# A sixteen-batch cross-attention layer whose last batch ends in another order

## The edit

The output product of the last batch alone is made in four parts: the part of group 0 is put behind the transposes of group 2, that of group 1 behind the transposes of group 3, that of group 2 behind the gate of the batch before, that of group 3 last. It gathers in the two banks of the logits. In every batch the gate now reads transposes of the raw rows of x1; the mean over the model width is taken out of the gate's weights once, at the beginning, and the row's rstd is multiplied onto the scores when they are copied out. In every batch GpSimd adds the output bias to the residual rows ahead of time, and VectorE's second addition goes. For the last batch the sums of group 3 come ahead of the low part of group 1, and the gate and the normalised rows of the batch before are moved within the last rounds.

```diff
...
-        rstd_x1 = sb("rstd_second", [P, TT])
+        rstd_x1 = [sb(f"rstd_second{n}", [P, TT]) for n in range(2)]
...
+        xres_ready = sem("xres_ready")
+        out = {k: x1_done if k == "y" else sem("out_" + k) for k in kinds}
...
-                if b.real():
+                if b.real() and not (kind == "y" and final(b)):
                     return kind, b, part
...
+        def final(b):
+            return isinstance(b.n, int) and b.n == B - 1
+
+        def output_at(b, bank, t):
+
+            return sim_ps[t][:, 0:D] if final(b) else bank[:, t * D:(t + 1) * D]
...
+            def output(b, bank, first, last_group):
+
+                pe.wait_ge(o_hi, nth(b, last_group))
+                pe.wait_ge(o_lo, nth(b, last_group))
+                for t in range(TT):
+                    rows = slice(t * P, (t + 1) * P)
+                    for m in range(2 * first, 2 * last_group):
+                        last = mm3(output_at(b, bank, t), (oth[:, m, rows], otl[:, m, rows]),
+                                   (wo[0][:, m, :], wo[1][:, m, :]), m == 0, m == MI - 1)
+                return last
...
                 elif kind == "y":
-                    pe.wait_ge(o_hi, nth(b, GROUPS))
-                    pe.wait_ge(o_lo, nth(b, GROUPS))
                     if not b.at_least(1):
                         pe.wait_ge(w_lo, len(PIECES))
-                    for t in range(TT):
-                        rows = slice(t * P, (t + 1) * P)
-                        for m in range(MI):
-                            last = mm3(bank[:, t * D:(t + 1) * D], (oth[:, m, rows], otl[:, m, rows]),
-                                       (wo[0][:, m, :], wo[1][:, m, :]), m == 0, m == MI - 1)
+                    if final(b):
+                        output(b, bank, 2, 3)
+                    last = output(b, bank, 3 if final(b) else 0, GROUPS)
                 elif kind == "x1t":
-                    pe.wait_ge(xn1_done, b.n + 1)
+                    pe.wait_ge(x1_done, b.n + 1)
                     for t in range(TT):
                         for k in range(KD):
                             last = nc.tensor.transpose(bank[:, k * S + t * P:k * S + (t + 1) * P],
-                                                       xn1[p][:, t, k * P:(k + 1) * P], ident[:, :])
+                                                       x1[p][:, t, k * P:(k + 1) * P], ident[:, :])
                 else:
                     pe.wait_ge(out["x1t"], b.n + 1)
+                    if not b.at_least(1):
+                        pe.wait_ge(centred, 5)
                     for t in range(TT):
                         for k in range(KD):
                             last = nc.tensor.matmul(bank[:, t * E:(t + 1) * E], x1t[:, k, t * P:(t + 1) * P],
...
+                if g == 1 and not b.at_least(1):
+                    pe.wait_ge(centred, 5)
...
             def block_of(beta):
                 for g in range(GROUPS):
                     (b, g1), (b2, g2) = groups(beta, g)
+                    ending = final(beta.shift(-1))
+                    if ending and g >= 2:
+                        if g == 2:
+                            job(beta, 3, 2)
+                            job(beta, 2, 0)
+                        continue
+                    if not beta.at_least(1) and beta.at_least(0) and g == 0:
+                        pe.wait_ge(small_in, 32)
+                        for k in range(KD):
+                            last = nc.tensor.matmul(pv_ps[1][:, 0:E], average[:, :], wgt[:, k, :], start=k == 0, stop=k == KD - 1)
+                        last.then_inc(mean_made, 1)
                     if b.real():
                         sim(b, g1)
                     ahead = jobs_ahead(beta, g)
...
                         job(beta, g, n)
                     if b2.real():
                         transposes(b2, g2)
+                    if ending:
+                        if g == 0:
+                            pe.wait_ge(biased, 2 * nth(beta, 0))
+                        output(beta.shift(-1), None, g, g + 1)
                     for n in jobs(beta, g)[ahead:]:
                         job(beta, g, n)
                     if b2.real():
...
+                if which == 1 and b.at_least(2):
+                    pool.wait_ge(out["gate"], b.n - 1)
+                nc.gpsimd.tensor_tensor((rstd_x[b.par], rstd_x1[b.par])[which][:, :], var[which][:, :], neghalf[:, :],
...
+            def add_output_bias(b):
+                if not b.at_least(1):
+                    pool.wait_ge(small_in, 32)
+                pool.wait_ge(xres_in[b.par], 16 * (b.turn + 1))
+                nc.gpsimd.tensor_tensor(xres[b.par][:, :, :], xres[b.par][:, :, :],
+                                        bout[:, :].unsqueeze(1).to_broadcast([P, TT, D]), ALU.add).then_inc(xres_ready, 1)
...
                     if g == 2 and beta.shift(-1).real():
                         rsqrt(1, beta.shift(-1))
+                    if b.real() and g == (2 if final(b) else 3):
+                        add_output_bias(b)
...
                 if kind == "y":
                     dve.wait_ge(made["y"], b.n + 1)
-                    dve.wait_ge(xres_in[p], 16 * (b.turn + 1))
+                    dve.wait_ge(xres_ready, b.n + 1)
                     if b.at_least(2):
                         dve.wait_ge(x1_stored[p], 16 * b.turn)
-                    nc.vector.tensor_tensor(x1[p][:, :, :], bank[:, :].rearrange("p (t c) -> p t c", t=TT),
-                                            xres[p][:, :, :], ALU.add).then_inc(out["y"], 1)
-                    dve.wait_ge(out["y"], b.n + 1)
-                    nc.vector.tensor_tensor(x1[p][:, :, :], x1[p][:, :, :],
-                                            bout[:, :].unsqueeze(1).to_broadcast([P, TT, D]), ALU.add).then_inc(x1_done, 1)
+                        dve.wait_ge(made["x1t"], b.n - 1)
+                    if final(b):
+                        for t in range(TT):
+                            last = nc.vector.tensor_tensor(x1[p][:, t, :], output_at(b, bank, t), xres[p][:, t, :], ALU.add)
+                        last.then_inc(x1_done, 1)
+                    else:
+                        nc.vector.tensor_tensor(x1[p][:, :, :], bank[:, :].rearrange("p (t c) -> p t c", t=TT),
+                                                xres[p][:, :, :], ALU.add).then_inc(x1_done, 1)
                     dve.wait_ge(x1_done, b.n + 1)
                     statistics(1, b, x1[p])
                 else:
                     dve.wait_ge(made["gate"], b.n + 1)
-                    nc.vector.tensor_copy(scores[:, :, bass.ds(TT * b.n, TT)].rearrange("p e t -> p t e"),
-                                          bank[:, 0:TT * E].rearrange("p (t e) -> p t e", t=TT)).then_inc(out["gate"], 1)
+                    dve.wait_ge(rstd_done[1], b.n + 1)
+                    for t in range(TT):
+                        last = nc.vector.tensor_scalar(scores[:, :, bass.ds(TT * b.n + t, 1)].rearrange("p e t -> p (e t)"),
+                                                       bank[:, t * E:(t + 1) * E], rstd_x1[p][:, t:t + 1], None, ALU.mult)
+                    last.then_inc(out["gate"], 1)
...
                     before = (b.shift(-1), GROUPS - 1) if g == 0 else (b, g - 1)
-                    if before[0].real():
+                    if before[0].real() and not (g == 0 and final(before[0])):
                         sums(*before)
+                    ending = final(beta.shift(-1))
+                    if ending and g == 2:
+                        job(beta, 3, 2)
                     for n in jobs(beta, g):
-                        job(beta, g, n)
+                        if not (ending and g == 3):
+                            job(beta, g, n)
+                    if final(b) and g == GROUPS - 1:
+                        sums(b, g)
                     if b2.real():
                         out_rest(b2, g2)
+                    if ending and g == 0:
+                        normal_x1(beta.shift(-2))
+                    if not beta.at_least(1) and beta.at_least(0) and g == 0:
+                        dve.wait_ge(mean_made, 5)
+                        nc.vector.tensor_tensor(wgt[:, :, :], wgt[:, :, :], pv_ps[1][:, 0:E].unsqueeze(1).to_broadcast([P, KD, E]),
+                                                ALU.subtract).then_inc(centred, 1)
                     if not beta.at_least(1) and beta.at_least(0) and g >= 2:
...
                     if g == 3 and d.real():
                         if d.at_least(2):
                             dve.wait_ge(xn1_stored[d.par], 16 * d.turn)
-                            dve.wait_ge(made["x1t"], d.n - 1)
-                        normal_x1(d)
+                        if not final(b):
+                            normal_x1(d)
...
```

More of the change, by code:

```diff
@@ L174, in first_attention @@
         made = {k: sem("made_" + k) for k in kinds}
-        out = {k: sem("out_" + k) for k in kinds}
+        xres_ready = sem("xres_ready")
```

(7 more changed lines are left out.)

## What the kernel has to compute

```python
x1 = x + (softmax(q @ k.T * scale) @ v) @ Wout.T + b_out      # 16 batches of 256 rows, 16 heads, 120 keys
xn = layernorm(x1)                                            # (x1 - mean) * rstd
scores = xn @ Wg.T                                            # 8 experts; the top 512 rows of each are chosen next
```

## Baseline

| what | us |
|---|---|
| median of three runs | 880.4 |
| the profiled execution's own time | 881.54 |
| its span | 879.8 |
| last batch: VectorE's inverted sums of group 3, start | 516.70 |
| last batch: GpSimd divides group 3, start; two operations | 516.98; 1.93 |
| last batch: store of xn, issue | 533.82 |
| store of xn, issue to landing, median of 16 | 2.2 |
| first operation of the next stage on TensorE, start | 537.74 |

### One profiled run, no edit

The page is one execution under the profiler, slowest core; times in us unless marked ns, Lnnn a source line. Parts: engine busy times, 40 slices in busy tenths (PEclk is TensorE's granted clock), DMA queues, the critical chain, the costliest instruction groups (busy, mean ns, idle before and its releaser), DMA issues. The chain is left out here.

```text
span 879.8 us, 18113 instructions
## 1 busy us (share of the span) xinstructions
PE 798.5 (91%) x6111; PEld 695.4 (79%) x6112; DVE 614.6 (70%) x1468; ACT 462.0 (53%) x1001; POOL 447.3 (51%) x482
## 2 busy tenths in 40 slices
PE   6889999999999999999999876877889999928997
PEld 6677888888888888888888655767778888827996
DVE  4677767777776786767777645774488889516996
ACT  4565665565566555656645533540355555415663
POOL 0355555555565554655555622432127777624665
PEclk9999999999999999999999987895699999977999
DMA  6301012102101110110110005300244455426652
GB/s 219 131 2 60 14 61 72 49 14 72 48 26 57 60 59 12 60 59 12 60 37 25 14 25 204 109 23 25 91 155 120 121 135 138 55 33 187 194 187 96
DMA packets 51932, 68.57 MB, mean 78 GB/s; under 512 B 8751, under 2 KB 46119, under 8 KB 50727
## 3 DMA queue, kind: packets, MB, share of 16 engines
q1 hardware_dynamic: 45735, 59.51, 20.7%
q0 software_dynamic: 6144, 8.39, 5.4%
HBM read 51.11 MB, written 16.78 MB: 77 GB/s over the span
## 5 line engine op out<-in xcount | busy, mean ns | idle before, releaser
L599 POOL TENSOR_TENSOR a_prob<-a_prob,a_negmax 128x480 f32<-128x480 f32 x128 | 123.6, 986 | 211.8 <-DVE a_negmax L755 211.8
L544 ACT ACTIVATE a_prob<-a_prob,a_rstd_b 128x240 f32<-128x240 f32 x256 | 112.9, 490 | 80.6 <-POOL a_prob L599 79.1
L607 POOL TENSOR_TENSOR a_prob<-a_prob,a_rden 128x480 f32<-128x480 f32 x128 | 126.2, 1007 | 2.2 <-DVE a_rden L765 2.2
L632 DVE TENSOR_TENSOR a_otl<-ap_pv,a_oth 128x512 fp32r<-128x512 f32 x64 | 44.2, 691 | 101.1 <-ACT a_oth L535 101.0
L746 DVE TENSOR_TENSOR a_prob<-ap_sim,a_bias 128x480 f32<-128x480 f32 x128 | 77.7, 648 | 7.0 <-PE ap_sim L415 7.0
L415 PEld LDWEIGHTS ap_sim<-a_kt,a_qt 64*128 64x128 f32 x1024 | 62.1, 187 | 24.5 <-issue 23.5
L330 PE MATMUL ap_job<-a_xth,a_wqhi 128*128 128x256 f32 x256 | 77.4, 302 | 2.1 <-ACT a_v L505 1.8
L428 PE MATMUL ap_t<-ident,a_prob 128*120 128x128 f32 x512 | 70.8, 281 | 8.4 <-POOL a_prob L607 8.4
L755 DVE TENSOR_REDUCE a_negmax<-a_prob 128x4 f32<-128x480 f32 x128 | 76.9, 642 | 0.0
L330 PE MATMUL ap_job<-a_wohi,a_oth 128*128 128x256 f32 x256 | 72.4, 283 | 3.4 <-DVE a_otl L632 3.2
L527 ACT COPY a_pt<-ap_t 120x512 f32<-120x512 f32 x128 | 69.7, 597 | 8.4 <-PE ap_t L428 8.4
(11 more groups left out here) (289 smaller groups left out, 2240.4 us busy)
## 6 DMA issues: line engine op xcount, KB each, us to landing
expert_raw<-in_we SPq DMA_DIRECT2D x8, 1536.0 KB, 7.9
a_xt<-in_xt SPq DMA_DIRECT2D x16, 256.0 KB, 3.0
a_xin<-in_x SPq DMA_DIRECT2D x16, 256.0 KB, 3.8
a_xres<-in_x SPq DMA_DIRECT2D x16, 256.0 KB, 2.7
x<-a_x SPq DMA_DIRECT2D x16, 256.0 KB, 3.8
xn<-a_xn SPq DMA_DIRECT2D x16, 256.0 KB, 2.2
l_x<-x SPq DMA_DIRECT2D x16, 256.0 KB, 3.0
l_xr<-x SPq DMA_DIRECT2D x16, 256.0 KB, 2.7
```

Of the source, the lines that this page charges most:

```text
L544: last = nc.scalar.activation(ap, ap, ACT.Exp, scale=rstd_x[b.par][:, t:t + 1])
L599: nc.gpsimd.tensor_tensor(ap, ap, negmax[g % 2][:, odd, :].unsqueeze(2).to_broadcast([P, TT * 2, J]), ALU.add).then_inc(shifted, 1)
L607: nc.gpsimd.tensor_tensor(ap, ap, rden[g % 2][:, odd, :].unsqueeze(2).to_broadcast([P, TT * 2, J]), ALU.mult).then_inc(normed, 1)
```

## Timing with the edit

The edit hardly moved the run time (-0.49%).

The changed kernel takes 877.4 us against 881.2 us (medians of 20 runs each); the ratio is 0.9951, with a 95% interval from 0.9936 to 0.9965, or 3.1 to 5.6 us less. One of the changed kernel's 20 runs took 1954.49 us and, being a slow one, does not count in the ratio. The profiled execution took 879.54 us, its span is 877.7 us.

A forecast was written before the change was run, and what follows sets the result against it. TensorE was taken to bound most of the first attention, and a latency chain closing in a barrier its end. Savings of 2.4 us up to the last product and 2.1 us behind it made 4.5 us: 875.9 us, range 873.5 to 878.8.

The forecast's parts named there:

- The forecast of 4.5 us: Ending of the first attention: 2.4 us saved up to the last product plus 2.1 us behind it.
- its first half: Last batch up to the last product: 4.3 - 4.2 + 2.3 = 2.4 us saved.
- 4.3 us saved behind the low part of the last group: Last batch's output product: only 12 of 48 matmuls, 1.4 us, stand behind the last group's low part, saving 4.3 us.
- 4.2 us by which the parts hold that low part up: TensorE, last batch: parts moved forward push the last group back by up to 4.2 us (2.8 half clock, 1.4 full).
- 2.3 us taken back by early sums and by TensorE's gaps: Last batch: sums taken first, about 2 us earlier, and TensorE's gaps take back some 2.3 us of the push-back.
- The gain behind the last product, forecast 2.1 us: Ending: bias gone, gate beside the statistics, store of normalised rows ends last; 6.2 us instead of 8.3.
- I count nothing for fifteen batches: Batches before the last: VectorE loses an addition, GpSimd gains one, neither engine is full; 0 us counted.
- the way to slower that I had named: GpSimd's 16 additions delay its subtractions or slow VectorE: 0.4 us per batch, 6.4 us back, about 882.3 us; slower 0.07.

## Review

### Why the sum held and four of its steps did not

The kernel became faster because the first attention's last batch ends sooner: from that batch's group 2 mask addition to the next stage (the ending) it took 38.03 us before and 33.59 us after (33.04 us in a second trace). The loop over the batches ahead of it gives 0.5 to 1.1 us of this back, and the measured gain is 3.1 to 5.6 us of 881. The gain in the ending lies nearly in halves on two stretches: up to the last product 2.5 us (3.05 us in the second trace), most of it by the output product in parts, and behind it 1.9 us, by the gate on raw rows and the missing bias addition. The forecast of 4.5 us has wrong terms in its first half, which cancelled, and leaves out the cost in the loop; so its closeness is in part luck.

**The gain up to the last product, forecast 2.4 us, was 2.5 us.** With the output product put back whole behind the last group, everything else changed, 1.84 us were lost again (29.07 us instead of 27.23; 2.39 us against the second trace). That is the product in parts. The other 0.66 us fit the bias addition that went from the batch before: the last group's mask addition comes 8.64 us after that of group 2 instead of 9.36, and TensorE's transposes of group 2 start 0.72 us sooner as well. The forecast was 4.3 us saved behind the low part of the last group (VectorE's last step before its product), less 4.2 us by which the parts hold that low part up, plus 2.3 us taken back by early sums and by TensorE's gaps. What the traces show:

- Of the 48 matmuls only 12, 1.4 us, were to stand behind the last low part. This step was mis-sized. The batch before's gate came first, so that group 2's part began at 523.45, when VectorE had just begun that low part (523.27 to 523.96), and of the 24 matmuls of groups 2 and 3, 20 started only behind it. From the low part to the last product it took 2.46 us instead of 1.4; before, 5.85 us. The gain of this step was 3.4 us, not 4.3. VectorE's low part in the kernel before ended at 523.56:

```profile
522.87 0.69 DVE L632 TENSOR_TENSOR a_otl<-ap_pv,a_oth 128x512 fp32r<-128x512 f32 x1 [2.96 <-ACT a_oth L535]
```

- The parts were to hold the last group up by 4.2 us, less the 2.3 us: 1.9 us. The 24 matmuls moved ahead of the last group's values did take about 4.0 us (514.71 to 517.20 and 519.53 to 520.99), and with the whole product put back the last low part was ready 1.74 us earlier (1.18 us against the second trace). So the net was near, but most of what is taken back has another source. Without the parts TensorE waits 0.9 us there, and its value products and transposes took 1.97 and 1.83 us, against 1.56 and 1.09 us with them. In all six traces with the parts these transposes took 1.09 us, in the two without them 1.83 and 1.96 us. Work filled into a slow, waiting engine cost less than its own time.
- The sums taken first were to give back time by coming about 2 us earlier. This step failed. With VectorE's old order put back the ending took 33.20 us, no more than the changed kernel's 33.59 and 33.04. The inverted sums do start 1.86 us earlier (514.84 instead of 516.70), but TensorE reaches their transposes by its own order at 518.69, when GpSimd's division has been done since 517.06:

```profile
515.12 1.94 POOL L643 TENSOR_TENSOR a_prob<-a_prob,a_rden 128x480 f32<-128x480 f32 x2 [1.58 <-DVE a_rden L816]
```

- The bias addition of the batch before was not in this half of the sum at all. Without the parts, but with it gone, the last low part was ready 22.99 us after the group 2 mask addition, and 23.85 us in the kernel before: 0.86 us, of which 0.72 us fit the addition. Thus 3.4 - 1.74 + 0.86 = 2.5 us.

**The gain behind the last product, forecast 2.1 us, was 1.94 us (8.30 to 6.36).** This held with its mechanism. With the bias back on VectorE this stretch was 7.09 us, 0.73 us longer. With the gate back on normalised rows the scores ended 7.34 us after the start of the last addition instead of 3.93, though 0.82 us of that is a slower TensorE in that trace; the stretch would have been about 7.7 us (an estimate, as a late store made it 8.69). Now the store of the normalised rows, issued at 530.14 and landing about 2.1 us later, ends the stage: the scores are done at 530.39, the next stage starts at 532.82.

**"I count nothing for fifteen batches" was off by about 1 us.** From the first maxima to group 2 of the last batch, the three traces in which VectorE adds the bias took 468.40 to 468.80 us, the four with GpSimd adding it and the gate on raw rows 469.28 to 469.89 us (470.50 us with the gate on normalised rows). The time is lost where VectorE works while GpSimd's addition is still running. In the first batch it is VectorE's last weight split, 1.22 us before and 1.55 us here, with GpSimd at work until 55.92. GpSimd, then VectorE, in the changed kernel:

```profile
54.63 1.29 POOL L650 TENSOR_TENSOR a_xres<-a_xres,a_bout 128x512 f32<-128x512 f32 x1
```

```profile
55.46 1.55 DVE L677 TENSOR_TENSOR a_wolo<-a_stage,a_wohi 128x1024 fp32r<-128x1024 f32 x1 [0.26 <-ACT a_wohi L507]
```

and the same split in the kernel before, with GpSimd idle:

```profile
56.41 1.22 DVE L632 TENSOR_TENSOR a_wolo<-a_stage,a_wohi 128x1024 fp32r<-128x1024 f32 x1 [0.26 <-ACT a_wohi L473]
```

The Trainium skill states, on the page "SBUF — State Buffer", section "Who interferes with whom", that a VectorE instruction with two SBUF inputs contends with a GpSimd instruction that reads SBUF. This trace agrees: both inputs of the split lie in SBUF, and it took 0.33 us more. Later it is the normalised rows, in every second batch, from the second to the fourteenth: where they meet the addition they take 0.84 us instead of 0.73. GpSimd, then VectorE, in the changed kernel, and VectorE in the kernel before:

```profile
115.64 1.28 POOL L650 TENSOR_TENSOR a_xres<-a_xres,a_bout 128x512 f32<-128x512 f32 x1
```

```profile
116.56 0.84 DVE L699 TENSOR_SCALAR a_xn<-a_x,a_mv,a_rstd_second 128x256 f32<-128x256 f32 x2
```

```profile
117.47 0.73 DVE L654 TENSOR_SCALAR a_xn<-a_x,a_mv,a_rstd_second 128x256 f32<-128x256 f32 x2
```

That happens seven times, each time with GpSimd's addition running, and the nine other pairs of the changed kernel, which do not meet it, take 0.73 us. All five traces with GpSimd adding have the slow split (1.52 to 1.55 us) and the seven slow pairs; the three others have neither. One time 0.33 us and seven times 0.11 us make 1.1 us. So the way to slower that I had named was this one, and it cost about 1 us, not 6.4. The bias on GpSimd thus saves 0.73 us at the end and costs as much or more in the loop. Loop and ending together took 506.83 us before, 502.87 and 502.93 us in the two traces of the changed kernel, and 502.68 us with the bias alone back on VectorE. With VectorE's old order it was 503.63 us with the bias on VectorE and 502.88 us with it on GpSimd. So this piece brought between nothing and 0.75 us. With bias and VectorE's order both undone the whole time was 0.9929 of before (0.9909 to 0.9949), no worse than the whole change (0.9963, 0.9945 to 0.9982, measured at the same time).

What stays open: what the bias costs ahead of the last product. With the bias alone back on VectorE, TensorE ran faster in that stretch and it did not grow (26.84 us); with VectorE's old order back as well it took 28.14 us, 0.9 to 1.5 us more than in the changed kernel, of which 0.72 us are the later transposes of group 2 and the rest goes with a slower TensorE (value products of 1.75 us instead of 1.56 and 1.44). When the clock rises in the ending differs between traces of one kernel, and no run holds it fixed. Nor was the gate of the batch before put back to its old place alone.

### What to carry to other kernels

Where an engine with an in-order queue is idle and slow at an ending, part of a long last product can be put ahead at less than its own cost; but look where that engine will stand before speeding up what feeds it, since the earlier sums here met a TensorE that was 1.6 us behind. Work moved to an engine that is not full can still cost time on another one beside it: about 1 us in the loop here, against 0.73 us won behind the last product. A last chain that needs a statistic only as a row factor can start from the raw rows and take the factor at its end; then the next thing in line, here a store, ends the stage. Read endings by stretches between fixed rows: two traces of the same kernel differed by 0.55 us there, while its whole time went from 874.4 to 881.1 us with the mean clock of the run.

### What the runs showed of the hardware

Kernels with the same program up to the last batch's end started at either speed: from 25 to 30 us the granted clock was 1.00 in three traces and 0.66 in a fourth, which reached its first maxima about 1 us later. One store of 256 KB took 4.5 us to land, where the median was 2.2 us, and ended a stage that it otherwise would not have ended. An addition of 128x512 took 1.28 us on GpSimd and 0.69 us on VectorE alone, but a median of 0.90 us on VectorE in the kernel before, in whose loop GpSimd works beside it. Two operations of VectorE took longer whenever they met GpSimd's addition: a weight split 1.52 to 1.55 us instead of 1.22, a pair of 128x256 normalisations 0.84 us instead of 0.73.
